# Layer norms by group: three groups ahead instead of two, and a clearing moved behind a layer

## The edit

VectorE writes the norms of three groups before the first product, and that of group g+3 in its work on group g. In `dense` this now stands ahead of the splitting of group g-1 and of the lists; in `dense_heads` it stays where it was. The clearing of `R`, the running sums of the third block, moves from ahead of the tables' layer to behind it, ahead of the wait for the tables' stores.

```diff
+AHEAD = 3
...
                 if ahead:
-                    ahead(0)
-                    ahead(1)
+                    for g in range(AHEAD):
+                        ahead(g)
                 for g in range(GROUPS):
...
                     if table:
                         dve.drain()
                         dve.sem_inc(table_ready, 1)
+                    if ahead and g + AHEAD < GROUPS:
+                        ahead(g + AHEAD)
                     if split is not None and g:
                         split_group(g - 1, split)
                     if listed and 0 <= g - LISTS_FROM < SETS:
                         prepare_lists(g - LISTS_FROM)
-                    if ahead and g + 2 < GROUPS:
-                        ahead(g + 2)
                     if behind:
                         behind(g)
...
             def dense_heads():
 
-                norm_group(0)
-                norm_group(1)
+                for g in range(AHEAD):
+                    norm_group(g)
...
-                    if g + 2 < GROUPS:
-                        norm_group(g + 2)
+                    if g + AHEAD < GROUPS:
+                        norm_group(g + AHEAD)
                 dve.drain()
...
                 invert_spreads()
+                dense([T, V], biases=["L2_gnn_mb1", "L2_gnn_gb1"], table=True, ahead=norm_group)
                 if fast:
                     dve.memset(R[:, :, :, :], 0.0)
-                dense([T, V], biases=["L2_gnn_mb1", "L2_gnn_gb1"], table=True, ahead=norm_group)
```

## The program it belongs to

```python
h = jnp.maximum(_layernorm(x, axis=-1), 0.0)
x = x + _L0_gnn_ref(h, edge_index, ...)        # GCN: x @ W_in, 3 convolutions, @ W_out
h = jnp.maximum(_layernorm(x, axis=-1), 0.0)
x = x + _L1_gnn_ref(h, edge_index, ...)        # 2 convolutions: segment_sum((h @ W)[src] * norm, dst)
h = jnp.maximum(_layernorm(x, axis=-1), 0.0)
x = x + _L2_gnn_ref(h, edge_index, edge_attr, ...)  # per edge: gelu([h[src], edge_attr] @ mW1 + mb1), gated, summed by dst
h = jnp.maximum(_layernorm(x, axis=-1), 0.0)
x = x + _L3_gnn_ref(h, qW, kW, vW, src, dst)   # q, k, v = h @ qW, h @ kW, h @ vW; 4 heads over the edges
```

## The kernel as it stood

| what | value |
|---|---|
| median of 3 runs | 6252.37 us (6251.18 to 6254.16) |
| the profiled execution: time, span | 6243.7 us, 6241.9 us |
| granted TensorE clock, mean of the span | 0.886 |
| busy share: TensorE, VectorE, ScalarE, GpSimd | 79%, 59%, 40%, 46% |
| layer of the fourth convolution, 1342 to 1408 us | TensorE 33.67 us busy, VectorE 31.05 us, clock 0.50 |
| tables' layer and the start of the gathers, 2035 to 2107 us | TensorE 47.07 us busy, VectorE 28.42 us, clock 0.62 |
| layer of q, k and v, 4574 to 4656 us | TensorE 62.04 us busy, VectorE 29.58 us, clock 0.72 |

### Profiler output for the unedited kernel

How to read it: one execution, slowest core, us unless ns; L and a number is a source line. 1 busy time by engine, 2 the same in 40 slices (tenths; PEclk the granted TensorE clock), 3 DMA queues, 4 the chain that set the end, 5 groups by cost and what they waited for, 6 DMA issues and landing times.

```text
span 6241.9 us, 94960 instructions
## 1 busy us (share of the span) xinstructions
PE 4919.0 (79%) x32966; PEld 2883.9 (46%) x32966; DVE 3682.3 (59%) x6227; ACT 2482.9 (40%) x4310; POOL 2872.5 (46%) x3038
## 2 busy tenths in 40 slices
PE   4888999979999655655655556556469999999999
PEld 3777777767777433323333333333433333333334
DVE  7999523242332444444444444444359999999998
ACT  5777300010000122322333222223137777777776
POOL 3100000000000266666666666666317777777777
PEclk9999999979999677777777777777679999999999
DMA  2333586838877233434333334333101111111111
GB/s 62 145 154 154 202 268 220 267 125 252 252 237 250 71 112 119 120 116 122 117 114 118 117 114 122 115 119 115 32 24 48 57 55 50 55 51 55 55 50 33
DMA packets 296196, 759.03 MB, mean 122 GB/s; under 512 B 81000, under 2 KB 183464, under 8 KB 289704
## 3 DMA queue, kind: packets, MB, share of 16 engines
q1 hardware_dynamic: 217352, 595.36, 29.2%
q0 software_dynamic: 78624, 160.79, 9.8%
HBM read 589.77 MB, written 166.22 MB: 121 GB/s over the span
## 4 chain that ended last, share of the span: by engine, by line
PE 48%; POOL 24%; issue 10%; DVE 9%; another core or an unknown queue 5%; DVEq 2%; ACT 1%; DMA 0%; SPq 0%; POOLq 0%
POOL GA L718 23%; PE p_e L1019 19%; PE p_e L1143 11%; PE p_tr L1156 9%; PE p_mm L1127 3%; PE p_mm L983 2%; DVE VA L1644 1%; PE p_tr L970 1%; DVE GA L1644 1%; DVE R L1644 1%; DVE GA L1646 1%; PE p_e L1104 1%; DVE VA L2047 1%; DVE M L1644 1%
## 5 line engine op out<-in xcount | busy, mean ns | idle before, releaser
L718 POOL DMA_INDIRECT GA<-table_mg,VA x1568 | 1490.0, 950 | 2236.7 <-DMA table_mg<-VA 1451.5
L2047 DVE TENSOR_TENSOR VA<-VA,p_mm 128x1024 f32<-128x1024 f32 (+1 forms) x1274 | 1418.8, 1156 | 136.5 <-POOL VA L817 122.4
L817 POOL TENSOR_SCALAR VA<-VA 128x1024 f32<-128x1024 f32 (+1 forms) x1274 | 1243.9, 995 | 467.4 <-ACT VA L1412 463.2
L1051 PE MATMUL p_e<-BD,EA 128*128 128x384 f32 x896 | 400.0, 600 | 526.6 <-ACT GA L1361 491.1
L1412 ACT ACTIVATE VA<-p_e 128x1024 f32<-128x1024 f32 (+1 forms) x637 | 621.7, 976 | 355.8 <-PE p_e L1143 355.8
L1889 DVE SCALAR_TENSOR_TENSOR R<-R,kp,M 128x97 f32<-128x97 f32 x1568 | 513.8, 328 | 332.9 <-issue 239.3
L1156 PE MATMUL p_tr<-VA,GA 128*32 128x512 f32 (+1 forms) x5096 | 648.3, 581 | 0.4 <-DVE VA L2047 0.2
L1862 DVE TENSOR_TENSOR M<-GA,p_mm 128x1344 f32<-128x1344 f32 x112 | 174.1, 1554 | 750.9 <-ACT GA L1361 734.7
L1019 PE MATMUL p_e<-GA,VA 128*128 128x288 bf16 x4802 | 608.5, 287 | 0.0
L1019 PE MATMUL p_e<-GA 128*128 128x288 bf16 x4802 | 606.0, 286 | 0.0
L1057 PE MATMUL p_e<-GA,C 128*128 128x384 f32 x896 | 432.2, 641 | 216.0 <-DMA GA<-table_mg,VA 215.7
(11 more groups left out here) (226 smaller groups left out, 7292.1 us busy)
## 6 DMA issues: line engine op xcount, KB each, us to landing
GA<-adj SPq DMA_DIRECT2D x98, 800.0 KB, 4.7
VA<-adj SPq DMA_DIRECT2D x98, 800.0 KB, 4.7
run_m<-R SPq DMA_DIRECT2D x112, 700.0 KB
GA<-adj SPq DMA_DIRECT2D x98, 768.0 KB, 4.6
VA<-adj SPq DMA_DIRECT2D x98, 768.0 KB, 4.6
H<-adj SPq DMA_DIRECT2D x56, 896.0 KB, 5.2
adj<-GA SPq DMA_DIRECT2D x25, 1568.0 KB, 5.2
adj<-VA SPq DMA_DIRECT2D x24, 1568.0 KB, 5.2
```

Source lines behind the costliest of these rows:

```text
L718: pool.indirect_dma_start(out=to, out_offset=None, in_=of, in_offset=bass.IndirectOffsetOnAxis(ap=at, axis=0)).then_inc(s, 16)
L817: pool.tensor_scalar(e, e, HIGH, LOW, ALU.min, ALU.max).then_inc(clipped, 1)
L1051: mm = pe.matmul(p_h[k][0:CH, 0:4 * D], EA[:, h, k // 2, :], BD[:, 2 * (k % 2):2 * (k % 2) + 2, :, :].rearrange("p a b f -> p (a b f)"), s ...
L2047: dve.tensor_tensor(e, e, p_mm[n % 2][:, 0:across(b)].unsqueeze(1).to_broadcast([P, 2, across(b)]), ALU.mult).then_inc(weighed, 1)
```

## Expected

Each of three layers was taken to run at its busier engine once the norm loop opens. The gains 28 + 22 + 2 + 19 = 71 us gave a forecast of 6181 us, range 6163 to 6205 us.

## Timing with the edit

New time over old: 0.9833, so faster.

| what | before | after |
|---|---|---|
| median of 8 runs each | 6251.47 us (6249.97 to 6256.27) | 6145.30 us (6133.12 to 6169.87) |
| ratio, 95% interval | | 0.9833 (0.9818 to 0.9848) |
| the profiled execution: time, span | 6243.7 us, 6241.9 us | 6163.1 us, 6161.2 us |
| granted TensorE clock, mean of the span | 0.886 | 0.887 |

The kernel became 106 us faster.

What follows compares the result with a forecast made beforehand.

Steps and rivals of the forecast that it cites:

- The mechanism, TensorE waiting for a norm that VectorE writes too late: In three layers TensorE and VectorE take turns; three groups ahead open this loop, so each layer runs at its busier engine.
- The step that failed: the clock: A fuller TensorE may be granted its higher clock earlier and add some us; not in the sum of 71 us.
- 19 us were forecast for the waits: Layer of q, k and v: TensorE waits 1.75 us per group for the norm; eleven groups give 19 us.
- 22 us were forecast: Tables' layer: TensorE waits 2.04 us per group, VectorE has time to spare; eleven groups give 22 us.
- Fourth convolution, 28 us forecast: VectorE is busier, some 3.06 us per group; about eleven groups lose 2.83 us each, 31 us, less 3 us: 28 us.
- the 3 us taken off for the last splitting: Fourth convolution: the last splitting now ends later than the last product, which takes 3 us off the 31 us.
- The clearing of the running sums: The clearing, 2.39 us ahead of the tables' first norm, moves into a wait: 2 us.
- Stores of the tables not the limit: Gathers began right behind the last store, so stores start earlier, and the gathering pass with them; no separate size.
- what follows moves up in full: All 71 us are on the path in all three places, since what follows began at once behind each layer.
- The one way in which the forecast would have ended slower: Stalls of 7.33 and 21.95 us behind the tables grow fourfold: 88 us more against 71 us less, 6269 us; slower 0.02.

## Looking back

### Why the forecast had the direction right and was a third too small

**The main cause.** Writing the norms earlier, one more group ahead and in the fourth convolution's layer also ahead of the splitting, opened a loop in which TensorE and VectorE took turns in three layers, and in two of them TensorE's granted clock rose with it. The layers became 32.6, 30.3 and 35.0 us shorter, 98 us of the 102.6 us by which the kernel is ahead when the attention starts, and the timed gain was 106 us. With the layer of q, k and v alone put back to two groups that layer took 87.2 us again in place of 50.5 us, and the kernel was 76 us faster than before in place of about 106 us.

**The mechanism, TensorE waiting for a norm that VectorE writes too late: right.** The waits of 3.15, 2.04 and 1.75 us ahead of each group's turning of tiles became 0.22, 0.24 and none.

**The step that failed: the clock.** The forecast counted each wait at its length and left the clock at "may be granted its higher clock earlier and add some us", outside the sum. That term was 28 us, in two layers. In the kernel before the waits kept the granted clock at 0.69 in the middle of the layer of q, k and v and 0.62 in the tables' stretch; in the middle of both layers it is 1.00 after the change. The clock's share was measured apart, by filling the waits of the kernel before with products that nobody reads: with two such products in each wait, so more work for TensorE, and the loop still closed, the layer of q, k and v fell from 85.5 to 69.6 us and that of the tables from 66.0 to 54.0 us, both at clock 1.00. The change brings them on to 50.5 and 35.7 us. So q, k and v splits into 16 us for the clock and 19 us for the opened loop (16 us by a second execution of the change, whose layer took 53.3 us), where 19 us were forecast for the waits; the tables' layer into 12 and 18 us, where 22 us were forecast. The waits were sized about right; the clock that they cost was not in the sum.

**Fourth convolution, 28 us forecast, 32.6 us measured: right, a little small.** VectorE's pace was read as 3.06 us per group and is 2.96 us, and the 3 us taken off for the last splitting were not lost. The third group and the earlier place share it: with two groups, but the norm ahead of the splitting, the layer took 48.9 us, halfway between 64.2 and 31.6 us. The clock has no part in this gain: it was 0.50 and settles at 0.50 again. At half clock TensorE's work for a group takes 2.74 of VectorE's 2.96 us, so a higher one had little to give.

**The clearing of the running sums, moved off the path, 2 us forecast: right.** The gap between the last step of the statistics and the first norm fell by 2.9 us, from 3.2 to 0.3 us (2029.0 to 2032.2 us and 1995.2 to 1995.4 us), and behind the layer the clearing stands in the wait for the stores.

**Stores of the tables not the limit, and what follows moves up in full: right.** The first gather came 67.1 us earlier (2098.2 and 2031.1 us), and the stretch from there to the layer of q, k and v kept its length to 0.5 us. The one way in which the forecast would have ended slower, VectorE's two stalls behind the tables' layer growing to four times their length, did not come: they were 7.33 and 21.95 us before and are 21.26 and 3.03 us after.

**What is not settled.** In the first profiled execution of the change the attention took 1595.9 us in place of 1574.1 us, at half clock in its last block, and this execution was only 80.6 us faster. The same happened to the kernel before with three useless products per wait, and to the change with the layer of q, k and v put back, while another profiled execution of the unedited change took 1573.1 us, at full clock. The change is therefore not needed for it, nor does it always bring it. Whether this makes up the spread of the timed runs, 6133 to 6170 us against 6250 to 6256 us before in the same set, was not shown; on the two other chips the kernel before spread over 21 and 31 us as well.

### What to carry to other kernels

Where two engines hand a group back and forth, compare the idle time of both: if neither is full, one more group in flight is worth the idle time of the busier one. If one of them is TensorE and its granted clock lies between 0.5 and 1.0, add the clock to the sum: take each TensorE duration at the full-clock value that other rows of the trace show, since the waits that go may be what held it down. Then ask whether the other engine leaves room for it: in the fourth convolution's layer VectorE needed 2.96 us for a group and TensorE 2.74 us at half clock, so the clock hardly mattered, and it did not rise for good. Filling a wait with useless products, no longer than the wait, shows the clock's share before anything is rebuilt.

### What the runs showed of the hardware

In the layer of q, k and v, waits far shorter than a group's work kept TensorE from the full clock: 1.75 us in every 6.67 us gave 0.69, and the same loop with two useless products filling the wait ran at 1.00, in 4.97 us per group. More work thus made a layer 15.9 us shorter.

A TensorE that is almost always busy need not run at full clock. After the change it was busy for 8.56 of 9 us in the fourth convolution's layer at 0.50, and for 5.52 of 6 us in the tables' layer at 1.00, with waits of 0.22 and 0.24 us per group. In the former the clock did read 1.00 from 1349 to 1352 us; it fell behind this wait and stayed at half:

```profile
1352.26 1.09 PE L971 MATMUL p_tr<-C,H 128*96 128x128 f32 x4 [1.37 <-DVE H L1742]
```

The middle of this layer read 0.50 in the three other traces with three groups ahead in it as well. Why this layer stays at half and the other at full is not shown.

The stretches at 0.69 and 0.62 are mixtures: single turnings of four tiles took about 1.09 or about 0.64 us, and a few in between, 0.71 to 0.86 us. The Trainium skill (TensorE: Matmul & The Clock Gate, "Part 1: The HAM clock gate") names two states of the clock, a cold one of 1.2 GHz and a warm one of 2.4 GHz; stretches here read 0.50 or 1.00 where they are uniform, which agrees.

The clock can fall at the same point of the same work in one execution and not in the next: behind one idle gap of 0.75 us at the start of the last attention block it went to 0.50 for the remaining 77 us in the profiled execution of the change, and stayed at 1.00 in the kernel before, with the same instructions at the same spacing ahead of it. That was worth 22 us of 6150 us. First the instruction behind the gap after the change, then before:

```profile
6082.81 0.59 PE L1144 MATMUL p_e<-R,GA 32*128 32x128 f32 x4 [0.75 <-DVE VA L2034]
```

```profile
6186.31 0.49 PE L1143 MATMUL p_e<-R,GA 32*128 32x128 f32 x4 [0.75 <-DVE VA L2033]
```
